# Graph-layer kernel: the edge bias is built in another PSUM bank and at another point of the step, and two copies of ScalarE change places

## The edit

In steps of the pipeline, TensorE makes the edge bias directly behind `l2_convolve` and ahead of `l0_aggregate`, and in bank 3 in place of bank 7; it stood behind `l1_x2T`. The waits for the banks follow: `l1_attend` waits for the copy of the bias out of bank 3, and `l2_support` waits for the edge inputs out of bank 7 rather than for the copy of the bias. The last group's bias keeps bank 7, and TensorE waits for the copy of the last but one ahead of the first pair chunk, which uses banks 0 to 3. On ScalarE the copy of x2 transposed goes ahead of the copy of layer 0's result into `x_all`.

```diff
             def l1_attend ...
                 free(pe, s_d1, q)
+                free(pe, s_ce, q - 2)
...
             def l2_support(q):
                 pe.wait_ge(s_x2e, q + 1)
-                free(pe, s_ce, q - 1)
+                free(pe, s_abe, q - 1)
...
-            def l3_bias(q):
+            def l3_bias(q, k=3):
                 pe.wait_ge(s_abe, q + 1)
-                nc.tensor.matmul(bank[7][:, :], ones16[:, :], bias16[:, 1, :, :], start=True, stop=False,
+                if k == 3:
+                    pe.wait_ge(s_d1, upto(q + 3))
+                nc.tensor.matmul(bank[k][:, :], ones16[:, :], bias16[:, 1, :, :], start=True, stop=False,
                                  skip_group_check=True)
                 for g in range(G):
-                    last = nc.tensor.matmul(bank[7][:, g * P:(g + 1) * P], nbs[:, g, :], w2n[:, :],
+                    last = nc.tensor.matmul(bank[k][:, g * P:(g + 1) * P], nbs[:, g, :], w2n[:, :],
...
                 if on[4]: l2_convolve(t - 4)
+                if on[5]: l3_bias(t - 5)
                 if on[0]: l0_aggregate(t)
                 if on[3]: l1_x2T(t - 3)
-                if on[5]: l3_bias(t - 5)
                 if on[1]: l0_x1T(t - 1)
...
             pe.wait_ge(s_d1, GROUPS)
+            pe.wait_ge(s_ce, LAST)
             edge_chunks(0, range(1), True)
...
-            l3_bias(LAST)
+            l3_bias(LAST, 7)
...
         # ScalarE
-            def l3_bias(q):
+            def l3_bias(q, k=3):
...
-                copy_bank(crest[:, 0, :, :], 7).then_inc(s_ce, 1)
+                copy_bank(crest[:, 0, :, :], k).then_inc(s_ce, 1)
...
                 if on[3]: keep(y1, t - 3, s_x2, s_x2k)
+                if on[3]: l1_x2T(t - 3)
                 if on[1]: keep(y0, t - 1, s_x1, s_x1k)
-                if on[3]: l1_x2T(t - 3)
                 if on[1]: l0_x1T(t - 1)
...
-            l3_bias(LAST)
+            l3_bias(LAST, 7)
```

## The program it belongs to

```python
x = _layernorm(x + _L0(x, adj, W0, b0))      # relu(cat(x, adj^T x / degree) @ W0^T + b0)
x = _layernorm(x + _L1(x, adj, W1, a1))      # h = x@W1; softmax(leaky(s_i+s_j)) @ h + adj @ h; leaky
x = _layernorm(x + _L2(x, adj, W2, b2))      # D^-1/2 (adj+I) D^-1/2 @ (x@W2) + b2
# last layer, over all pairs i, j:
hi = x @ W1e[:128];  hj = x @ W1e[128:]
h = relu(hi[:, :, None, :] + hj[:, None, :, :] + b1)
y = layernorm(h @ W2e + b2e) * gamma + beta
x = _layernorm(x + einsum('bij,bijh->bih', adj, y))
```

## The kernel as it stood

| | us |
|---|---|
| median of 3 runs | 2930.89 (2929.18 to 2932.6) |
| the profiled execution, its own time | 2926.47 |
| its span in the profile | 2924.6 |
| mean granted TensorE clock, share of full speed | 0.99 |
| window 400 to 2900 us, 2500 us long: GpSimd / ScalarE / VectorE / TensorE busy | 2488.45 / 2493.42 / 2363.11 / 2320.25 |
| window 110 to 200 us (the layers), 90 us long: ScalarE / TensorE / VectorE / GpSimd busy | 77.07 / 78.32 / 68.66 / 52.41 |
| window 200 to 280 us (the layers), 80 us long: TensorE / ScalarE / VectorE / GpSimd busy | 68.91 / 68.63 / 63.47 / 46.90 |

### Profiler output for the unedited kernel

The page is one execution under the profiler, slowest core; times in us unless marked ns, Lnnn a source line. Parts: engine busy times, 40 slices in busy tenths (PEclk is TensorE's granted clock), DMA queues, the critical chain, the costliest instruction groups (busy, mean ns, idle before and its releaser), DMA issues.

```text
span 2924.6 us, 101287 instructions
## 1 busy us (share of the span) xinstructions
PE 2636.2 (90%) x20130; PEld 2403.7 (82%) x20130; DVE 2644.2 (90%) x10517; ACT 2790.5 (95%) x18627; POOL 2716.0 (93%) x7515
## 2 busy tenths in 40 slices
PE   5888699999999999999999999999999999999997
PEld 4776488888888888888888888888888888888887
DVE  4878389999999999999999999999999999999998
ACT  3888599999999999999999999999999999999998
POOL 2556599999999999999999999999999999999998
PEclk9999899999999999999999999999999999999999
DMA  3343200000000000000000000000000000000000
GB/s 95 111 123 104 61 18 8 5 8 8 8 8 8 5 8 8 8 8 8 6 7 8 8 8 8 7 6 8 8 8 8 8 6 8 8 8 8 8 5 7
DMA packets 117243, 56.31 MB, mean 19 GB/s; under 512 B 32064, under 2 KB 115520, under 8 KB 117056
## 3 DMA queue, kind: packets, MB, share of 16 engines
q1 hardware_dynamic: 117056, 54.69, 6.9%
HBM read 35.78 MB, written 18.87 MB: 19 GB/s over the span
## 4 chain that ended last, share of the span: by engine, by line
POOL 74%; issue 12%; ACT 7%; PE 4%; DVE 1%; POOLq 1%; DMA 0%; SPq 0%; ACTq 0%; DVEq 0%
POOL hid L847 73%; ACT y L588 2%; ACT junk L722 1%; PE psum L400 1%; POOL fin L853 1%; ACT att L625 1%; PE psum L487 1%; DVE acc L1102 1%; POOLq L844 0%; PE psum L520 0%; PE psum L446 0%; ACT supp L655 0%; DMA rowB<-in_L_gnn_b_dram 0%; ACT crest L579 0%; ACT adjT L579 0%
## 5 line engine op out<-in xcount | busy, mean ns | idle before, releaser
L847 POOL TENSOR_SCALAR hid<-ab 128x128 f32<-128x128 f32 x7168 | 2481.5, 366 | 0.0
L1102 DVE SCALAR_TENSOR_TENSOR acc<-psum,wt,acc 128x128 f32<-128x128 f32 x8064 | 2154.3, 337 | 53.9
L722 ACT ACTIVATE junk<-psum 128x128 f32<-128x128 f32 x8192 | 2161.2, 384 | 7.9 <-PE psum L559 1.5
L722 ACT ACTIVATION_READ_ACCUMULATOR junk<-psum 128x1 f32 x8192 | 2042.5, 317 | 0.0
L559 PEld LDWEIGHTS psum<-w2c,hid 128*128 128x128 f32 x14336 | 1930.2, 192 | 70.6
L559 PE MATMUL psum<-w2c,hid 128*128 128x128 f32 x14336 | 1933.1, 275 | 0.0
L552 PE MATMUL psum<-cb,ones 128*128 128x512 bf16 x2048 | 782.1, 382 | 191.0 <-POOL hid L847 125.1
L712 ACT ACTIVATE hida<-ab 128x128 f32 (+1 forms) x1024 | 513.2, 514 | 0.0
L552 PEld LDWEIGHTS psum<-cb,ones 128*128 128x128 bf16 x2048 | 202.7, 99 | 297.6 <-DVE acc L1102 285.3
L559 PE MATMUL psum<-w2c,hida 128*128 128x128 f32 x2048 | 312.4, 275 | 0.0
L559 PEld LDWEIGHTS psum<-w2c,hida 128*128 128x128 f32 x2048 | 269.8, 192 | 0.1
(11 more groups left out here) (124 smaller groups left out, 1203.9 us busy)
## 6 DMA issues: line engine op xcount, KB each, us to landing
cb<-c_kept SPq DMA_DIRECT2D x512, 10.5 KB
c_kept<-c SPq DMA_DIRECT2D x48, 128.0 KB, 3.0
xq<-in_x_dram SPq DMA_DIRECT2D x16, 256.0 KB, 2.8
adjq<-in_adj_dram SPq DMA_DIRECT2D x16, 256.0 KB, 2.9
x_all<-in_x_dram SPq DMA_DIRECT2D x16, 256.0 KB, 3.4
adj_all<-in_adj_dram SPq DMA_DIRECT2D x16, 256.0 KB, 3.8
adjr<-in_adj_dram SPq DMA_DIRECT2D x16, 256.0 KB, 2.8
a_kept<-ats SPq DMA_DIRECT2D x16, 256.0 KB, 2.4
```

The costliest lines, as they stand in the source:

```text
L722: last = nc.scalar.activation(junk[:, slot * J + m, :], z_of(c, m), ACT.Square, accum_out=ss[:, slot, m:m + 1])
L847: last = nc.gpsimd.tensor_scalar(hid[:, h % HR, m, :], ab[:, buf, 0, :], BIG, ab[:, buf, 1, j:j + 1], ALU.min, ALU.max)
L1102: nc.vector.scalar_tensor_tensor(out=a, in0=z_of(c, m), scalar=wt[:, slot, m:m + 1], in1=before, op0=ALU.mult, op1=ALU.add).then_inc(s_acc, 1)
```

## On the chip

Change in run time: -0.18%.

The kernel after took 2927.94 us (median of 22 runs, 2925.21 to 2933.09) against 2933.91 us of the kernel before in as many runs: the ratio is 0.9982, with a 95% interval of 0.9975 to 0.9988, so 5.3 us less, or 3.5 to 7.3. The forecast was 2929 us.

The account below looks back on a forecast made before the run. The prediction held that two rings nearly tie in layer steps of about 17.8 us; +2 us in nine loop steps and -4 us in step 5 or 6 and the tail sum to -2 us: 2929 us, range 2921 to 2935 us.

Parts of the forecast that it names:

- second ring: From layer 0's norm through aggregation, store and GpSimd's factors to the next norm: slack a few tenths of a us at most.
- the lengthening of the ring: Bias matmuls, about 1.2 us, between convolution and aggregation, where TensorE idled 0.51 us: aggregation ends 0.5 to 0.6 us later.
- the gain of a free step: Ring through ScalarE and TensorE: support product no longer waits for the bias copy out of bank 7, 0.9 us a step saved.
- in the nine steps with that wait the 0.9 us isn't collected: Loop steps where GpSimd's split waits for the c_kept store: each grows by some 0.25 us, about +2 us.
- the end of the layers: Four tail steps without aggregation, counted with step 5 or 6: about 0.9 us gained each, -4 us together.
- The forecast of -2 us: Whole kernel: about +2 us in nine loop steps and -4 us in step 5 or 6 and the tail, giving 2929 us.

Follow-up runs that it names:

- second trace of the kernel after: The kernel after run once more, unchanged, with a new trace: 2919.93 us against 2924.7 of the kernel before on the same chip, ratio 0.9986.

## Review

### Why the prediction was right, and which terms were off

**The main cause.** A step's length is told here by the gap between two of ScalarE's copies of the edge bias. The larger part of the gain comes from the bank. Before, TensorE could not start the product x2 W2 until ScalarE had copied the edge bias out of bank 7, and ScalarE then waited 0.94 us for that product in each step; with the bias in bank 3 the wait is gone. With the bias put back to its old place in TensorE's order, but left in bank 3, steps 6 and 15 took 17.07 and 17.08 us, against 17.79 before and 16.53 with the whole change: the bank gives 0.71 us, and the place ahead of the aggregation another 0.55. From the copy of step 5 to that of step 17 the whole change gained 3.1 us, the bank alone 2.1, in one trace of each kernel. With GpSimd's wait for the store taken out of both kernels, all ten loop steps took 17.80 us without the change and 16.54 us with it: 1.26 us a step for bank and place together. The exchange of ScalarE's two copies brings nothing measurable: made alone in the kernel before, it left no step up to 17 shorter, and with the old order put back into the changed kernel the ratio to before is 0.998 (0.9971 to 0.9989), where the whole change had 0.9986 (0.9977 to 0.9995) on that chip.

**Right: most of that is not collected in the loop.** The prediction said that a second ring nearly ties (layer 0's norm, edge inputs, convolution, aggregation, SyncE's queue, the store of the split bias, GpSimd's split behind it, and GpSimd's factors for the next norm), that the bias ahead of the aggregation lengthens it, and that the steps bound by it grow by some 0.25 us. Steps 7 to 14 grew from 17.87 us to 18.07 in one trace and 18.41 in another, where TensorE's clock fell once, in a step of 20.20 us. ScalarE's norm of layer 0 waited 11.4 and 12.6 us for the factors in eight steps. Taking the split out from in front of the factors made these steps 16.54 us in the changed kernel, and 17.80 in the kernel before: the store's wait was worth about 0.07 us a step before the change and 1.5 after it. The ring is 14.9 us and the time that the store takes to land, 2.71 to 3.66 us in the trace with 18.07, so these steps vary one by one with the landing.

On such a wait the Trainium skill, "DMA: Bandwidth & Descriptors", section "Rules for kernel authors", says to issue a DMA early and to wait on its semaphore late, behind other work. The traces agree: the store landed 2.9 us after its issue in the median, and GpSimd waited for it with independent work standing behind; with that work put ahead of the wait the landing took as long (3.0 us), and the step became 1.5 us shorter.

**Off: the lengthening of the ring.** The prediction took 0.5 to 0.6 us for the later aggregation, though its own terms, 1.2 us of bias less 0.51 us of idle time, make 0.7. From the start of layer 0's norm to the issue behind the aggregation it is 7.04 us against 6.67: 0.37 us. In the chains of waits the bias takes 1.1 us there and fills the 0.51 us in which TensorE had idled for the projection, and the aggregation directly behind it takes 0.91 us where it took 1.14 from idle.

**Off: the gain of a free step was 1.25 us, not 0.9.** A free step is one that the store does not bind. In it ScalarE lost two waits for TensorE, 0.94 us at the scaled support and 0.52 us at x1 transposed, and got one of 0.21 us at the attended product. The prediction counted the first alone. The second goes with the new place of the bias, which the prediction had only as a cost: with the old place and the new bank ScalarE still waited 0.43 us there.

**Wrong step: "in the nine steps with that wait the 0.9 us isn't collected".** It is eight of the ten loop steps, and the ninth with a wait for the store gained the whole 1.25 us. In step 15 SyncE has no more inputs to load, so the store is issued right behind adjq, 0.61 us after it, where the other steps have two loads in between and 2.2 us; GpSimd waited 0.95 us for it, and the step took 16.54 us in place of 17.79.

**Wrong step: the end of the layers.** The prediction gave the four steps without an aggregation and step 5 or 6 0.9 us each, 4 us in all. Steps 6, 16 and 17 gained 1.26, 0.90 and 1.21 us. Step 18, compared at full clock, gained nothing: 13.85 us in the changed kernel, 13.91 in the kernel before with GpSimd's split put later. Step 19, in which GpSimd sits idle for 15 us, took 22.65 us against 22.73 before, but 20.96 to 21.64 us in three other traces with the bias in bank 3, so whether it gains stays open. What wasn't forecast at all are 1.6 us in the last group, whose inputs are made between the first chunks of the pair stage: its edge inputs and bias run at the full clock of 2.4 GHz in the changed kernel, and partly at 1.2 GHz before. The eight float32 products of the bias there took 1.91 us before and 1.05 after. Three of three traces with the other groups' bias in bank 7 have the slow ones; of five with it in bank 3, four have the fast ones, one of them with the bias at its old place, and the fifth, of an execution in which the clock had fallen in the loop steps too, has the slow ones. Why the clock falls in the one and not in the other, no run here settles.

**The sum.** From the kernel before to the second trace of the kernel after, at equal clock in step 18: -1.26 (step 6), +1.57 (steps 7 to 14), -1.27 (step 15), -2.11 (steps 16 and 17), -0.14 (steps 18 and 19), -1.62 (last group), which is -4.8 us. Measured were 4.1 us by the ratio on that chip (1.5 to 6.7; the medians differ by 4.8), and 5.3 us (3.5 to 7.3) in the first comparison. That the sum comes so close is in part luck: in the trace of the kernel before the clock fell in step 18, which took 16.51 us, and by the two traces as they are the sum is -7.4 us.

The forecast of -2 us had the direction and the small size. The 2.8 us that it lacked are 1.7 in the loop, nearly all of it step 15, and 1.6 in the last group, less 0.5 that the first and the last steps gave less than forecast. That its 2929 us lies 1 us from the measured 2927.94 is luck: it was counted from the 2931 us of the first three runs of the kernel before, whose median over 22 runs was 2933.91.

### What to carry to other kernels

When a wait is taken off a chain, look for the ring that is next, in the kernel's own trace: a value that is ready 0.03 us before its use marks one. Here the gain of 1.26 us a step was lost to the next ring in eight of the ten loop steps, and with GpSimd's residual of layer 1 and its factors moved ahead of the independent wait for the store it was collected: the ten steps took 12.2 us less. Count the steps in which each ring is complete, since the first and the last ones lack parts of it. When a change has several parts, put each back alone: here the new place costs time in the steps that the second ring binds and saves it in the others.

### What the runs showed of the hardware

In some stretches with little work for TensorE, the granted clock was at its lower level (1.2 GHz) for part of the time. A step at the end of the layers took 16.5 us in place of 13.9 with the same instructions on TensorE: step 18 had a mean granted clock of 0.79 in the trace of the kernel before and 1.00 with another order on GpSimd alone. That is half of what the whole change is worth, in one step of one execution.

The clock fell with TensorE busy too: in one execution, with ScalarE's copies in their old order, six loop steps in a row had a granted clock of 0.91 to 0.92 and took 19.8 to 21.0 us, and the whole took 2936.08 us, where the median of that kernel was 2919.78.

The last of three stores of 128 KB each from SBUF to DRAM, issued one behind the other by SyncE, took 2.71 to 3.66 us from its issue to its landing in eight steps of one trace.
